# The tanh gelu of a gated layer computed from Square and Tanh, in a four-layer attention kernel

## The chip, the cores and the metric

The kernel runs on one core of a Trainium2 chip. The metric is the time of one execution on the device in microseconds; where one number is given for a kernel it is the median of its runs. A core has a tensor engine (TensorE, PE in the profile; PEld is its loading of weights), a vector engine (VectorE, DVE), a scalar engine (ScalarE, ACT) which also evaluates functions such as exp and gelu from tables, GpSimd (POOL) and SyncE (SP), which issues the DMAs here. Matrix products are written to PSUM banks of 128x512 fp32; operands lie in SBUF.

## What is computed

Four layers are run one after another on `x` (8 x 256 x 128) with a context of 8 x 512 x 96. Only the end of the first layer is touched by the change:

```python
h = h + _attention(_layer_norm(h, ln1_g, ln1_b), _layer_norm(h, ln1_g, ln1_b), wq1, wk1, wv1, wo1, bo1)
h = h + _attention(_layer_norm(h, ln2_g, ln2_b), context, wq2, wk2, wv2, wo2, bo2)
x = _layer_norm(h, ln3_g, ln3_b) @ w_ff1 + b_ff1
lin, gate = jnp.split(x, 2, axis=2)
h = h + lin * jax.nn.gelu(gate) @ w_ff2 + b_ff2
return h
```

Each attention has 16 heads. `gelu` is the tanh form, 0.5 u (1 + tanh(sqrt(2/pi) (u + 0.044715 u^3))). After this layer come a cross attention of one head over an "audio" projection of the context, a block of self attention, cross attention and an ungated layer with the erf gelu, and a cross attention with rotary positions. All arithmetic is fp32; some products are split into high and low parts.

## The kernel before

The eight batch elements are taken in two streams, `s` = 0 and 1, so the pair is passed four times. A pass consists of ten attention phases: `self0`, `cross0`, `self2`, `cross2` and `l3`, each for both streams. While one stream's attention runs, a chain of steps of the other stream (`mid0`, `mid1`, `mid2`, ...) is laid between its units. The tables `STEPS`, `PAIR` and `PACE` say which step comes at which unit; `run_rounds` writes each engine's instructions in that order, once for the program's "first" segment, once for the body of a loop of three passes, and once for the last pass. Nothing reorders them on the chip: each engine takes its own list in order and waits on semaphores where a line says so.

The gated layer is in the chain `mid1`, which runs beside `cross0` of stream 1 (for stream 0) and beside `self2` of stream 0 (for stream 1). Its steps are:

- `ln3`: TensorE transposes the normalised tokens `xhat`; ScalarE makes `xz` of it with gain and bias (`affine`, L1054); TensorE makes two gate products, `g0` and `g1` (L715), each of two blocks of 128x256. ScalarE applies `Gelu_apprx_tanh` with the bias column and writes `hidden` (L1124), and gives the bank back.
- `l0`, `l1`: TensorE makes the linear products (also L715); VectorE adds the bias and multiplies with `hidden` (L1527), and gives the bank back.
- `down`: TensorE multiplies `hidden` with `wff2` (`project_out`, L623). VectorE adds the result to `x` (L1405).

`g0`, `g1`, `l0` and `l1` of stream 0 all use one bank, `chain_bank`, so each product waits until the one before has been read. For stream 1, `g1` and `l1` use the spare bank, named `queries_m`. `fill_bank` is that wait. `idle_products` puts products without use into a bank ahead of some steps; `down` of stream 1 has four of them.

`table_for` (L1093) loads ScalarE's table ahead of need, by a probe of one column: for gelu ahead of `affine`, and for exp behind the fourth gelu. The attention needs exp: in `cross0`, for every unit, VectorE takes the maximum of the scores (`nmax`, L1707), ScalarE the exp (`probs`, L1233), TensorE transposes the probabilities (L553), and ScalarE and VectorE copy them in turns (L1034, L1728). Every second unit begins a head: ScalarE copies its queries to `t_hi` (L1034) and VectorE makes the rest `t_lo` (L1337). After every two heads, TensorE makes `heads_out` (L951) and transposes the inverse sums `rinv`; ScalarE copies that to `scale_t` (L1034) and VectorE multiplies (`scale_out`, L1740), the first operand being in the bank. In `self2`, VectorE takes maxima too, and writes them into the queries as shifts (L1714, L1715) ahead of the exps.

## Time and profile before

| | |
|---|---|
| median of 3 runs | 2287.76 us (2284.5 to 2293.73) |
| profiled execution, first to last instruction | 2278.0 us |
| TensorE busy | 1879.0 us (82%) |
| VectorE busy | 1333.5 us (59%) |
| ScalarE busy | 1205.6 us (53%) |
| GpSimd busy | 365.1 us (16%) |
| mean granted clock of TensorE | 0.948 of full speed |

The profile is of one execution. Of that execution only the span is recorded, from its first to its last instruction; the median is of whole executions. A row of a timeline gives start, duration, engine, line, operation and operands, and in brackets how long the engine had been idle and whose work ended that. Neighbouring rows that are alike are merged, and one fp32 product of TensorE appears as two instructions, so that `x4` at L715 is two blocks. Consecutive instructions of an engine overlap a little, so starts are closer together than durations add up to. A row of the chain gives start, duration and the piece of work which the end of the execution depended on then.

### The profile page before, as it was taken

The numbers are of one execution on the slowest core, as the hardware profiler recorded it, in microseconds if no ns is written. First come the engines' busy times: TensorE is split into PE (matmuls) and PEld (weight loads), VectorE is DVE, ScalarE is ACT, GpSimd is POOL, SyncE is SP. The second block draws the span as 40 slices with busy tenths as digits, with TensorE's granted clock in tenths as the row PEclk, the third lists the DMA queues.
The fourth block names the chain that finished last, engine by engine and source line by source line (L and its number), as shares of the span: only waits on it lengthen the run. The fifth ranks groups of instructions, "written<-read, shape, count | busy, mean of one in ns | idle before, by whom it ended". The sixth has DMA issues, their size and how long they took to land.

```text
span 2278.0 us, 41207 instructions
## 1 busy us (share of the span) xinstructions
PE 1879.0 (82%) x13471; PEld 1421.8 (62%) x13471; DVE 1333.5 (59%) x3255; ACT 1205.6 (53%) x2794; POOL 365.1 (16%) x835
## 2 busy tenths in 40 slices
PE   1889897788689988787878998878778898987887
PEld 1678666555477766555557777655556776765555
DVE  2667565763266756676236766666625675666742
ACT  1556453457465644356645655445665555543565
POOL 0000003422100001342210000143220000023321
PEclk7999999999899999999989999999899999999999
DMA  6000000000000000000000000000000000000000
GB/s 133 7 1 1 1 1 1 1 1 1 19 2 1 1 1 1 1 1 1 1 19 1 1 1 1 1 1 2 1 9 9 1 1 1 1 1 1 1 1 6
DMA packets 23860, 13.73 MB, mean 6 GB/s; under 512 B 9202, under 2 KB 23156, under 8 KB 23636
## 3 DMA queue, kind: packets, MB, share of 16 engines
q1 hardware_dynamic: 23636, 10.92, 2.1%
q8 instruction: 119, 1.95, 0.4%
q14 instruction: 105, 0.86, 0.1%
HBM read 9.86 MB, written 1.05 MB: 5 GB/s over the span
## 4 chain that ended last, share of the span: by engine, by line
PE 59%; DVE 22%; ACT 9%; issue 5%; POOL 2%; SPq 1%; DMA 1%; POOLq 0%; ACTq 0%; DVEq 0%
PE heads_out L951 9%; DVE nmax L1707 6%; PE turned L553 5%; PE chain_bank L623 4%; PE heads_out L890 4%; PE turned L877 3%; PE scores L483 3%; PE scores L485 3%; PE scores L484 3%; PE chain_bank L553 3%; PE scores L856 2%; PE heads_out L553 2%; PE chain_bank L483 2%; PE queries_m L483 2%; PE chain_bank L485 2%
## 5 line engine op out<-in xcount | busy, mean ns | idle before, releaser
L1707 DVE TENSOR_REDUCE nmax<-scores 128x1 f32<-128x512 f32 (+1 forms) x768 | 516.8, 685 | 153.4 <-PE scores L856 78.7
L1233 ACT ACTIVATE probs<-scores,nmax 128x256 f32<-128x256 f32 (+1 forms) x512 | 293.3, 578 | 43.1 <-DVE nmax L1707 41.3
L1249 ACT ACTIVATE probs_t<-turned 128x512 f32<-128x512 f32 x384 | 219.2, 597 | 123.1 <-PE turned L877 117.2
L951 PE MATMUL heads_out<-probs_t,v 128*64 128x256 f32 (+1 forms) x2560 | 257.9, 389 | 4.2 <-ACT probs_t L1259 3.2
L1834 POOL TENSOR_TENSOR rstd<-var_eps,minus_half 128x2 f32<-128x2 f32 x80 | 58.2, 728 | 1241.4 <-DVE var_eps L1378 1199.3
L553 PE MATMUL turned<-ident,probs 128*128 128x128 f32 x1536 | 234.7, 275 | 5.1 <-ACT probs L1233 4.5
L553 PEld LDWEIGHTS turned<-ident,probs 128*128 128x128 f32 x1536 | 188.9, 142 | 44.3 <-ACT probs L1233 11.1
L1909 POOL CAST q_mask<-q_t 32x256 fp32r<-32x256 f32 x384 | 159.2, 415 | 287.3 <-DVE q_t L1431 86.4
L877 PE MATMUL turned<-shifted_mask,k_t 128*128 128x256 f32 x768 | 177.1, 323 | 27.8 <-ACT probs_t L1249 23.9
L1034 ACT ACTIVATE t_hi<-queries_m 128x256 fp32r<-128x256 f32 (+1 forms) x256 | 98.3, 384 | 176.6 <-PE queries_m L485 175.8
L856 PE MATMUL scores<-k_t,q_mask 128*128 128x256 f32 (+1 forms) x512 | 171.8, 392 | 24.0 <-DVE nmax L1707 11.1
L951 PEld LDWEIGHTS heads_out<-probs_t,v 128*64 128x64 f32 (+1 forms) x2560 | 126.0, 119 | 87.3 <-issue 18.0
L877 PEld LDWEIGHTS turned<-shifted_mask,k_t 128*128 128x128 f32 x768 | 134.4, 207 | 68.3 <-ACT probs_t L1249 53.5
L1337 DVE TENSOR_TENSOR t_lo<-queries_m,t_hi 128x256 fp32r<-128x256 f32 (+1 forms) x256 | 107.0, 418 | 78.5 <-ACT t_hi L1034 76.3
L1034 ACT ACTIVATE scale_t<-heads_out 128x256 f32<-128x256 f32 x128 | 49.3, 385 | 186.7 <-PE heads_out L553 186.7
L1740 DVE TENSOR_TENSOR out_t<-heads_out,scale_t 128x256 f32<-128x256 f32 x128 | 54.4, 425 | 154.8 <-ACT scale_t L1034 154.8
L1034 ACT ACTIVATE probs_t<-turned 128x512 f32<-128x512 f32 x192 | 114.9, 599 | 52.8 <-PE turned L553 48.0
L1745 DVE COPY out_t<-heads_out 128x256 f32<-128x256 f32 x96 | 40.4, 421 | 173.8 <-PE heads_out L951 113.2
L1728 DVE COPY probs_t<-turned 128x512 f32<-128x512 f32 x192 | 130.8, 681 | 9.6 <-PE turned L553 9.5
L1921 POOL CAST shifted_mask<-q_t 32x256 fp32r<-32x256 f32 x256 | 102.0, 399 | 212.8 <-ACT q_t L1034 132.5
L483 PE MATMUL queries_m<-x_hi,m_hi 128*128 128x256 f32 (+1 forms) x256 | 95.2, 372 | 48.2 <-DVE t_lo L1337 29.2
L856 PEld LDWEIGHTS scores<-k_t,q_mask 128*128 128x128 f32 x512 | 88.3, 196 | 51.6 <-DVE nmax L1707 27.8
(337 smaller groups left out, 4054.9 us busy)
## 6 DMA issues: line engine op xcount, KB each, us to landing
...
```

The source lines that it names most:

```text
L483: nc.tensor.matmul(out, a_hi, b_hi, start=True, stop=False)
L485: return nc.tensor.matmul(out, a_hi, b_lo, start=False, stop=True)
L553: return nc.tensor.transpose(out, in_, ident[:, :])
L856: last = nc.tensor.matmul(bank[:, k * S:k * S + ph.keys], q_mask[:, h % 4, qb * P:(qb + 1) * P], k_t[s][:, h // 4, 0:ph.keys], start=True, ...
L877: last = nc.tensor.matmul(PT[n % 2][:, k * S:(k + 1) * S], k_t[ph.s][:, g, kb * P:(kb + 1) * P], shifted_mask[:, i, :], start=True, stop=True)
L951: last = nc.tensor.matmul(O[rows, 0:S], stationary, probs_t[:, h % ph.slots, kb, :], start=(kb == 0), stop=(kb == ph.kb - 1))
L1034: return nc.scalar.activation(out, in_, ACT.Copy, scale=scale)
L1233: last = nc.scalar.activation(out, src, ACT.Exp, bias=nmax[:, h * QB + qb:h * QB + qb + 1], accum_out=sums[:, qb, h:h + 1])
L1249: nc.scalar.activation(half_probs[:, v % ph.halves, :, :], bank[:, :].rearrange("p (k q) -> p k q", k=2), ACT.Exp).then_inc(sem["attention ...
L1707: nc.vector.tensor_reduce(out, src, AX.X, ALU.max, negate=True).then_inc(sem["attention_max"], 1)
L1728: nc.vector.tensor_copy(turned_place(ph, u), turned_in_bank(ph, 1)).then_inc(sem["attention_copied1"], 1)
L1909: signal(nc.gpsimd.tensor_copy(q_mask[rows, i, :], f32(q_t[ph.s][rows, g, :])), "attention_mask")
```

## The change

The gelu is no longer read from its own table. With u the gate with its bias, it is computed as 0.5 u (1 + tanh(c sqrt(2/pi) u (u^2 + 1/c))), c = 0.044715:

- ScalarE writes Square(u) to `gate` (four instructions of 128x256, in the place of the gelus), a part of `v` that is unused there, and signals `gelu_squared`; later one Tanh over 128x1024, in place, with the constant as its scale. Both `table_for` calls of this layer are gone.
- VectorE adds the bias to the gate products (`gate_x`, four of 128x256, L1532), and it is now VectorE that gives back the banks of `g0` and `g1`. One pass of 128x1024 makes the argument, (u^2 + 1/c) u (L1537). The products with `l0` and `l1` take `gate_x` in the place of gelu (L1545). A last pass of 128x1024, (tanh + 1) times `hidden` (L1553), stands ahead of the addition of `down`.
- TensorE's `down` waits for that last pass (`gelu_made`), not for the bank of `l1`.
- `wff2` is halved once at the start, on VectorE.

```diff
--- before.py
+++ after.py
@@ -27,6 +27,7 @@
 PROBS_SLOTS = 5
 EPS = 1e-5
 EPS_L2 = 1e-12
+GELU_CUBIC = 0.044715
 ENGINES = 5
 
 
@@ -399,6 +400,8 @@
         v_heads = {phase: [t[:, k * TB:(k + 1) * TB] for t in v_ones] for k, phase in enumerate(("self2", "cross2", "l3"))}
 
         hidden = [t[:, 0:4, :] for t in out_t]
+        gate_x = [t[:, 4:8, :] for t in out_t]
+        gate = [t[:, 3072:4096].rearrange("p (a q) -> p a q", a=4) for t in v]
         q_stack = [t[:, 0:4, :].rearrange("p a c -> p (a c)").rearrange("p (b h c) -> p b h c", b=QB, h=H)
                    for t in out_t]
         ctx_nat = [t[:, 0:2, :].rearrange("p a c -> p (a c)")[:, 0:TB * C].rearrange("p (b n) -> p b n", b=TB)
@@ -719,7 +722,7 @@
                     if IDLE_PRODUCTS.get((name, s, "down")):
                         fill_bank((name, s, "down"))
                         idle_products((name, s, "down"))
-                    pe.wait_ge(sem[bank_read((name, s, "l1"))], FILL[name, s, "l1"])
+                    pe.wait_ge(sem["gelu_made"], rank(s, name) + 1)
                     project_out(name, s, "down", 4, hidden[s], lambda j: wff2[:, j, :])
 
                     yield "x1_t"
@@ -1115,16 +1118,17 @@
                         value_copy(name, s, k)
                 elif name == "mid1":
                     yield "ln3"
-                    table_for(ACT.Gelu_apprx_tanh)
                     affine(name, s, "ln3", "ln3", "ln3g", "ln3b")
                     for r in range(2):
                         act.wait_ge(sem[filled((name, s, f"g{r}"))], FILL[name, s, f"g{r}"])
                         for k in range(2):
                             j = 2 * r + k
-                            last = nc.scalar.activation(hidden[s][:, j, :], bank_of((name, s, f"g{r}"))[:, k * S:(k + 1) * S],
-                                                        ACT.Gelu_apprx_tanh, bias=cols_of["bff1"][:, 4 + j:5 + j])
-                        last.then_inc(sem[bank_read((name, s, f"g{r}"))], 1)
-                    table_for(ACT.Exp)
+                            last = nc.scalar.activation(gate[s][:, j, :], bank_of((name, s, f"g{r}"))[:, k * S:(k + 1) * S],
+                                                        ACT.Square, bias=cols_of["bff1"][:, 4 + j:5 + j])
+                        last.then_inc(sem["gelu_squared"], 1)
+                    act.wait_ge(sem["gelu_argument"], rank(s, name) + 1)
+                    nc.scalar.activation(gate[s], gate[s], ACT.Tanh, scale=GELU_CUBIC * float(np.sqrt(2 / np.pi))
+                                         ).then_inc(sem["gelu_tanh"], 1)
                     yield "x1_t"
                     act.wait_ge(sem[filled((name, s, "x1_t"))], FILL[name, s, "x1_t"])
                     copy(x_hi[s][:, :], Y[:, 0:S]).then_inc(sem["x1_high"], 1)
@@ -1359,6 +1363,7 @@
             dve.wait_ge(sem["kept_loaded"], 16 * n_kept)
             for tile in (rows_of["bsa"][:, 0:D], rows_of["bcaq"][:, :]):
                 then(nc.vector.tensor_scalar(tile, tile, q_scale, None, ALU.mult), "setup_chain")
+            then(nc.vector.tensor_scalar(wff2[:, :, :], wff2[:, :, :], 0.5, None, ALU.mult), "setup_chain")
             for name in ("g1", "beta1"):
                 then(nc.vector.tensor_scalar(cols_of[name][:, :], cols_of[name][:, :], float(D) ** -0.5, None,
                                              ALU.mult), "setup_chain")
@@ -1518,6 +1523,19 @@
                     yield "hat"
                     normalised((name, s, "ln3"), xs)
                     add_row(s, "bff2")
+                    yield "ln3"
+                    for r in range(2):
+                        key = name, s, f"g{r}"
+                        dve.wait_ge(sem["gelu_squared"], 2 * rank(s, name) + r + 1)
+                        for k in range(2):
+                            j = 2 * r + k
+                            last = nc.vector.tensor_scalar(gate_x[s][:, j, :], bank_of(key)[:, k * S:(k + 1) * S],
+                                                           cols_of["bff1"][:, 4 + j:5 + j], None, ALU.add)
+                        last.then_inc(sem[bank_read(key)], 1)
+                    dve.wait_ge(sem[bank_read((name, s, "g0"))], FILL[name, s, "g0"])
+                    dve.wait_ge(sem[bank_read((name, s, "g1"))], FILL[name, s, "g1"])
+                    nc.vector.scalar_tensor_tensor(gate[s], gate[s], 1 / GELU_CUBIC, gate_x[s], op0=ALU.add,
+                                                   op1=ALU.mult).then_inc(sem["gelu_argument"], 1)
                     for r in range(2):
 
                         yield f"l{r}"
@@ -1526,9 +1544,14 @@
                             j = 2 * r + k
                             last = nc.vector.scalar_tensor_tensor(
                                 hidden[s][:, j, :], bank_of((name, s, f"l{r}"))[:, k * S:(k + 1) * S], cols_of["bff1"][:, j:j + 1],
-                                hidden[s][:, j, :], op0=ALU.add, op1=ALU.mult)
+                                gate_x[s][:, j, :], op0=ALU.add, op1=ALU.mult)
                         last.then_inc(sem[bank_read((name, s, f"l{r}"))], 1)
                     yield "down"
+                    dve.wait_ge(sem["gelu_tanh"], rank(s, name) + 1)
+                    dve.wait_ge(sem[bank_read((name, s, "l0"))], FILL[name, s, "l0"])
+                    dve.wait_ge(sem[bank_read((name, s, "l1"))], FILL[name, s, "l1"])
+                    nc.vector.scalar_tensor_tensor(hidden[s], gate[s], 1.0, hidden[s], op0=ALU.add, op1=ALU.mult
+                                                   ).then_inc(sem["gelu_made"], 1)
                     add_projected(name, s, "down")
 
                     yield "x1_lo"
```

TensorE, GpSimd and SyncE have the same instructions in the same order before and after. ScalarE's list of the program holds 33 rows of table loads before and 25 after; the lists hold the body of the loop once, so the eight rows are sixteen loads executed. Three places of the lists changed as follows. The first is ScalarE's list in the `mid1` chain of stream 0, beside `cross0`. `out_t` is the tile that holds `hidden`, `v` the one that holds `gate`. Before:

```order
L1034 ACTIVATE probs_t<-turned 128x4x128
L1093 ACT_TABLE_LOAD
L1093 ACTIVATE table_probe<-ident 128x1
L1054 ACTIVATE xz<-chain_bank,col_ln3b,col_ln3g 128x256
L1124 ACTIVATE out_t<-chain_bank,col_bff 128x256 x4
L1093 ACT_TABLE_LOAD
L1093 ACTIVATE table_probe<-ident 128x1
L1233 ACTIVATE probs,sums<-scores,nmax 128x512
L1034 ACTIVATE t_hi<-queries_m 96x256
L1233 ACTIVATE probs,sums<-scores,nmax 128x512
L1034 ACTIVATE probs_t<-turned 128x4x128
```

After:

```order
L1037 ACTIVATE probs_t<-turned 128x4x128
L1057 ACTIVATE xz<-chain_bank,col_ln3b,col_ln3g 128x256
L1126 ACTIVATE v<-chain_bank,col_bff 128x256 x4
L1130 ACTIVATE v<-v 128x1024
L1237 ACTIVATE probs,sums<-scores,nmax 128x512
L1037 ACTIVATE t_hi<-queries_m 96x256
L1237 ACTIVATE probs,sums<-scores,nmax 128x512
L1037 ACTIVATE probs_t<-turned 128x4x128
```

The loads and probes are gone, and Tanh stands ahead of the exp of the next unit and of `t_hi`. The second is VectorE's list at the same place. Before:

```order
L1707 TENSOR_REDUCE nmax<-scores 128x1 x2
L1728 COPY probs_t<-turned 128x4x128
L1337 TENSOR_TENSOR t_lo<-queries_m,t_hi 96x256
L1527 SCALAR_TENSOR_TENSOR out_t<-chain_bank,col_bff,out_t 128x256 x4
L1707 TENSOR_REDUCE nmax<-scores 128x1
L1733 RECIPROCAL inv<-sums 128x2x2
L1734 COPY rinv<-inv 128x256
L1740 TENSOR_TENSOR out_t<-heads_out,scale_t 128x256
L1405 TENSOR_TENSOR x<-chain_bank,x 128x256
```

After:

```order
L1730 TENSOR_REDUCE nmax<-scores 128x1
L1532 TENSOR_SCALAR out_t<-chain_bank,col_bff 128x256 x4
L1537 SCALAR_TENSOR_TENSOR v<-v,out_t 128x1024
L1730 TENSOR_REDUCE nmax<-scores 128x1
L1751 COPY probs_t<-turned 128x4x128
L1341 TENSOR_TENSOR t_lo<-queries_m,t_hi 96x256
L1545 SCALAR_TENSOR_TENSOR out_t<-chain_bank,col_bff,out_t 128x256 x4
L1730 TENSOR_REDUCE nmax<-scores 128x1
L1756 RECIPROCAL inv<-sums 128x2x2
L1757 COPY rinv<-inv 128x256
L1763 TENSOR_TENSOR out_t<-heads_out,scale_t 128x256
L1553 SCALAR_TENSOR_TENSOR out_t<-v,out_t 128x1024
L1410 TENSOR_TENSOR x<-chain_bank,x 128x256
```

The bias passes and the argument stand ahead of a maximum, a copy and `t_lo`; the last pass stands behind L1763, which is `scale_out` (L1740 before). The third is VectorE's list in `mid1` of stream 1, beside `self2`. Before:

```order
L1707 TENSOR_REDUCE nmax<-scores 128x2
L1527 SCALAR_TENSOR_TENSOR out_t<-chain_bank,col_bff,out_t 128x256 x2
L1707 TENSOR_REDUCE nmax<-scores 128x2
L1714 CAST out_t<-nmax 128x2x4
L1715 TENSOR_TENSOR out_t<-nmax,out_t 128x2x4
L1527 SCALAR_TENSOR_TENSOR out_t<-queries_m,col_bff,out_t 128x256 x2
L1405 TENSOR_TENSOR x<-chain_bank,x 128x256
L1707 TENSOR_REDUCE nmax<-scores 128x2 x2
```

After:

```order
L1532 TENSOR_SCALAR out_t<-chain_bank,col_bff 128x256 x2
L1532 TENSOR_SCALAR out_t<-queries_m,col_bff 128x256 x2
L1537 SCALAR_TENSOR_TENSOR v<-v,out_t 128x1024
L1730 TENSOR_REDUCE nmax<-scores 128x2
L1545 SCALAR_TENSOR_TENSOR out_t<-chain_bank,col_bff,out_t 128x256 x2
L1730 TENSOR_REDUCE nmax<-scores 128x2
L1737 CAST out_t<-nmax 128x2x4
L1738 TENSOR_TENSOR out_t<-nmax,out_t 128x2x4
L1545 SCALAR_TENSOR_TENSOR out_t<-queries_m,col_bff,out_t 128x256 x2
L1553 SCALAR_TENSOR_TENSOR out_t<-v,out_t 128x1024
L1410 TENSOR_TENSOR x<-chain_bank,x 128x256
L1730 TENSOR_REDUCE nmax<-scores 128x2 x2
```

The same passes are added, the four with the bias and the argument ahead of the first maximum, and the last behind the product with `l1`, with the two small shift passes (L1737, L1738) between the products.

## Rows read from the trace of the kernel before

**Rows 1.** the page: span, and busy time of each engine

```profile
span 2278.0 us, 41207 instructions
PE 1879.0 (82%) x13471; PEld 1421.8 (62%) x13471; DVE 1333.5 (59%) x3255; ACT 1205.6 (53%) x2794; POOL 365.1 (16%) x835
```

**Rows 2.** chain that ended last, stream 0, third pass: start us, us, what

```profile
1370.27 0.02 issue
1370.29 1.28 ACT L1093
...
1380.79 0.89 DVE out_t L1527 x2
```

**Rows 3.** timeline of ScalarE, stream 1, third pass: start us, us, operation [idle before]

```profile
1464.96 0.56 ACT L1054 ACTIVATE xz<-chain_bank,col_ln3b,col_ln3g 128x256 f32<-128x256 f32 x1 [0.45 <-PE chain_bank L553]
...
1469.22 0.84 ACT L1124 ACTIVATE out_t<-queries_m,col_bff 128x256 f32<-128x256 f32 x2 [0.87 <-PE queries_m L715]
1470.08 1.28 ACT L1093 ACT_TABLE_LOAD   x1
```

**Rows 4.** chain that ended last, stream 1, third pass

```profile
1465.58 1.90 PE chain_bank L715 x4
...
1473.12 2.06 PE chain_bank L623 x16
```

**Rows 5.** groups by line: xcount | busy us, mean ns

```profile
L1093 ACT ACT_TABLE_LOAD x64 | 82.1, 1283 | 1.1
```

**Rows 6.** timeline of TensorE, stream 0, third pass

```profile
1370.46 0.44 PE L553 MATMUL chain_bank<-ident,xhat 128*128 128x128 f32 x2 [0.93 <-DVE xhat L1384]
...
1386.06 1.95 PE L623 MATMUL chain_bank<-wff,out_t 128*128 128x128 f32 x16
```

**Rows 7.** timeline of ScalarE, stream 0, third pass

```profile
1371.69 0.55 ACT L1054 ACTIVATE xz<-chain_bank,col_ln3b,col_ln3g 128x256 f32<-128x256 f32 x1
...
1376.46 0.84 ACT L1124 ACTIVATE out_t<-chain_bank,col_bff 128x256 f32<-128x256 f32 x2 [2.16 <-PE chain_bank L715]
...
1378.72 0.67 ACT L1233 ACTIVATE probs<-scores,nmax 128x512 f32<-128x512 f32 x1
```

**Rows 8.** groups by line and shape, VectorE and ScalarE

```profile
L1259 ACT ACTIVATE probs_t<-turned 128x1024 f32<-128x1024 f32 x64 | 65.5, 1023 | 46.6 <-PE heads_out L951 41.6 <-PE turned L922 5.0
...
L1745 DVE COPY out_t<-heads_out 128x256 f32<-128x256 f32 x96 | 40.4, 421 | 173.8 <-PE heads_out L951 113.2 <-PE heads_out L890 60.5
...
L1337 DVE TENSOR_TENSOR wv_lo<-probs_t,wv_hi 128x1024 fp32r<-128x1024 f32 x1 | 1.2, 1224 | 2.5 <-ACT wv_hi L1034 2.5
...
L1361 DVE TENSOR_SCALAR row_bcaq<-row_bcaq 128x128 f32<-128x128 f32 x1 | 0.2, 227 | 0.0
```

**Rows 9.** timeline of VectorE, stream 1, third pass

```profile
1469.59 0.69 DVE L1707 TENSOR_REDUCE nmax<-scores 128x2 f32<-128x512 f32 x1 [5.10 <-PE scores L856]
...
1471.18 0.68 DVE L1707 TENSOR_REDUCE nmax<-scores 128x2 f32<-128x512 f32 x1
...
1472.19 0.87 DVE L1527 SCALAR_TENSOR_TENSOR out_t<-queries_m,col_bff,out_t 128x256 f32<-128x256 f32 x2
```

**Rows 10.** timeline of VectorE, stream 0, fourth pass

```profile
1931.45 0.42 DVE L1337 TENSOR_TENSOR t_lo<-queries_m,t_hi 96x256 fp32r<-96x256 f32 x1 [0.54 <-ACT t_hi L1034]
1931.79 0.86 DVE L1527 SCALAR_TENSOR_TENSOR out_t<-chain_bank,col_bff,out_t 128x256 f32<-128x256 f32 x2
```

**Rows 11.** timeline of VectorE, stream 0, third pass

```profile
1379.78 0.42 DVE L1337 TENSOR_TENSOR t_lo<-queries_m,t_hi 96x256 fp32r<-96x256 f32 x1 [0.50 <-ACT t_hi L1034]
...
1386.67 0.42 DVE L1740 TENSOR_TENSOR out_t<-heads_out,scale_t 128x256 f32<-128x256 f32 x1 [1.90 <-ACT scale_t L1034]
```

**Rows 12.** a window of stream 0: PE, PEld, DVE, ACT, POOL busy (x), PEclk

```profile
1374.30:1376.50 2.20, 2.15 (x5) 1.79 (x6) 0.00 (x0) 0.04 (x1) 0.00 (x0) 0.50 0.00 0
```

**Rows 13.** timeline of TensorE, stream 1, fourth pass

```profile
2018.13 1.13 PE L715 MATMUL chain_bank<-xz,wff 128*128 128x256 f32 x4 [0.66 <-ACT xz L1054]
...
2024.09 2.05 PE L623 MATMUL chain_bank<-wff,out_t 128*128 128x128 f32 x16 [0.60 <-DVE out_t L1527]
```

## Prediction, made before the changed kernel ran

> **What bounds the kernel now.** I read the page first, then the chain of waits at the places where the change acts, then the timelines of the engines there. TensorE is busy 1879.0 of the 2278.0 us of the profiled execution [rows 1]. All engines run hand-written orders, and TensorE takes its work in one fixed order, so whatever it waits for is lost for the layer steps and the attention together. The reader is to see that at both kinds of place TensorE stops for the gated layer, since its next instruction in the queue is a product of that layer. There are eight such places: `mid1` of stream 0 and of stream 1 in each of four passes. The profiled span is 2278.0 us and the median of the three runs 2287.76 us; the roughly 10 us between them lie outside the first and last instruction. I add the difference of the span to the median.
>
> At the place of stream 0, in the third pass, the chain runs through the first table load, then gelu, VectorE's product and TensorE in turn [rows 2]. The second table load isn't on that chain itself, but it delays the next exp, and with it `t_hi`, `t_lo` and the product behind them; in two passes of four that comes last. At the place of stream 1 no table load is on the chain: TensorE's transposes (under filler products) end after the first load, and ScalarE is idle for microseconds after the second; the chain goes by the product and the maxima to `down` [rows 3, 4].
>
> **What is taken away.** Sixteen of the 64 table loads of 1.283 us [rows 5]; eight belong to stream 0, and only those can give time back. The first is worth this: the transposes begin at 1370.46 and take 0.44 [rows 6], and ScalarE could start the affine step at 1370.94, with the 0.04 us that such a hand-over takes; it started at 1371.69 [rows 7]. That is 0.75 us. The second puts the exp 1.42 us behind the last gelu (1377.30 to 1378.72) [rows 7], and so is worth up to 1.4 us. For stream 1 both are worth nothing: the affine step still waited for TensorE there (0.45 us in this pass), and the second load has ScalarE's idle time over it [rows 3]. The 8 Tanh (1.02 us each by the exp of the same size [rows 8]) and 16 us fewer on ScalarE's busy time decide nothing by themselves.
>
> What a removed load is worth is also where a page speaks otherwise. The row shows no gap ahead of a load: in the chain the copy ahead ends at 1370.27, 0.02 us of issue follow, the load takes 1.28, and it ends at 1371.57 with the affine step begun at 1371.69 behind a probe of 0.20 that overlaps it [rows 2, 7]. The Trainium skill, "ScalarE: Activation LUTs", section "What ACT_TABLE_LOAD costs", counts about 1.38 us of drain on top of 1.283 us, 2.66 us for a switch. The load's length agrees with the trace, the drain isn't there. By the page the eight loads of stream 0 would give back about 21 us instead of 8.6 us and the sum below would be some 12 us lower; I go by the row.
>
> **What is added, with its price.** VectorE gets, in each place, four passes of 128x256 out of PSUM with a bias column and two of 128x1024 in SBUF. The nearest row for the first is the product it does there already, 0.89 us for two in the chain, 0.86 or 0.87 in other rows [rows 2, 9, 10]; a plain copy of the size is 0.421 us [rows 8], and with the 0.08 us by which neighbours overlap (a `t_lo` of 0.42 begun at 1931.45, the next pass at 1931.79 [rows 10]), two are 0.76. I take 0.86. The nearest for the second is a two-operand pass of exactly 128x1024 in SBUF: 1.22 us [rows 8]. So VectorE's busy time grows by 8 x (2 x 0.86 + 2 x 1.22) = 33 us. It has idle time there (5.10 us ahead of one maximum [rows 9]), but the question is who waits.
>
> **Stream 0, step by step** (third pass). The affine step comes 0.75 earlier. The bank of `g0` is now given back by VectorE, behind Square: + 0.04 + 0.86, so `g1` starts 0.15 later than before. TensorE's order is untouched: scores, transposes and `l0` follow. Square of `g1` ends 0.15 later than gelu did; then come one after another the two bias passes (0.04 + 0.86), the argument (0.04 + 1.22) and Tanh (0.04 + 0.93, its 1.02 less the overlap with the next). The exp queued behind Tanh thus starts 3.13 us behind Square where it started 1.42 behind gelu: 0.15 + 3.13 - 1.42 = 1.86 us late. `t_hi` is queued behind it, `t_lo` waits for `t_hi`, and the product with `l0` is queued behind `t_lo` on VectorE. `t_lo` began at 1379.78 [rows 11], so the product can begin at 1379.78 + 0.34 + 1.86 = 1381.98 instead of 1380.79 [rows 2]: 1.19 late, and `l1` with it. In the last pass, and in the first, the product had followed `t_lo` at once [rows 10]: 1.86 late. Then the second loss. `down` waited only for the `l1` product, long past when its turn came behind `heads_out`. Now it waits for the last pass over `hidden`, and in VectorE's order that pass stands behind `scale_out` of the attention, which waits for ScalarE's copy of the transposed `rinv`, the very product that TensorE does just ahead of `down`. `scale_out` began at 1386.67 [rows 11], `down` at 1386.06 [rows 6]; now down can begin at 1386.67 + 0.34 + 1.22 + 0.05 = 1388.28, 2.22 later, besides the shift. Sum: 1.19 + 2.22 = 3.41 us in two passes, 4.08 in two, **15.0 us** in all. What hid `scale_out` before was `down` itself, and that cover is gone.
>
> **Stream 1, step by step** (third pass). Gelu of `g1` ended at 1470.06, and `down` began at 1473.12: 3.06 us [rows 3, 4]. Now, counted from the end of Square: bias passes to 0.90, argument 0.94 to 2.16, then in order a maximum (0.61 at its pitch), the product `l0` (0.79), 1.01 us of the next maximum and the two small shift passes (1471.18 to 1472.19 [rows 9]), the product `l1` (0.87), a hand-over, the last pass (1.22), 0.05 to TensorE: 6.67 us. That is 3.61 us late. The maximum of 1469.59 used to fill the time ahead of `l0`; it is now behind the argument. The filler products wait for the bank of `l0`, and so are no cover but come late themselves. The other passes give 3.3 (first) and 3.6: **14.1 us**. Tanh (ready 3.2 us behind Square) is not late here.
>
> **Setup.** Halving `wff2` is one more pass in a chain that ends what TensorE waits for at the start. A 128x128 pass took 0.227 us [rows 8]; four times the columns takes between 0.4 and 0.7. I take 0.4. Sum so far: 15.0 + 14.1 + 0.4 = 29.5 us.
>
> **The granted clock.** Stream 0's idle pieces were followed by 0.50 of the clock (1.2 instead of 2.4 GHz) [rows 12]. Its price can be read at stream 1: from `g0` to `down` it took 7.54 us in the third pass, with a first product at 1.90 us, and 5.96 in the fourth, where the first took 1.13 [rows 4, 13]: 1.6 us for one such stretch. The change adds about 2 us of idle TensorE ahead of `down` in each place. I can't read from the trace whether each brings another stretch at 0.50. Bounds: 0 (the existing stretch only moves) and all eight, 13 us. I take four of eight, 6 us, since nothing in the rows leans to either end. Forecast: 29.5 + 6 = +35 us, **2323 us**.
>
> **Rivals.** (a) *It becomes free*, the other side: VectorE's new passes lie in its idle time, and only what table loads cost on the path is left: 4 x (0.75 + 1.4) = 8.6 us less, 2279 us, and some microseconds less still if the stretches at 0.50 go too. For it: 5.10 us of idle ahead of a maximum, 16 switches fewer. It decides from the point at which the last pass is done before `heads_out` ends; against it, that pass stands behind `scale_out` in VectorE's queue and cannot pass it. 0.04. (b) *Half is absorbed*: attention work that was ready fills TensorE behind the stalls, +15 to 18 us, 2304 us. Against it: TensorE has one order, nothing runs ahead; for it, some waits of the layer that follow (`xz`, `x_lo`) could be paid once. 0.09. (c) *A clock stretch at each place*: 29.5 + 13 = +42.5, 2330 us, a few more where a stretch costs more than 1.6. 0.17. (d) *The tables still switch*: Tanh could sit in another table than exp and bring two loads back, + 8 x 1.4 = 11 us at stream 0, 2334 us. Against it, the changed order holds no load around Square and Tanh at any of the places. 0.01. (e) *A switch costs more than its load*: if ScalarE also stood still around each load, for about as long again as the load takes, 8 x 1.28 = 10 us more would come back and the time would be 2313 us; the 0.02 us of issue ahead of the load speaks against it [rows 2]. 0.01. The page "ScalarE: Activation LUTs" of the Trainium skill, named above, would make this the rule. The forecast's own case has 0.68.
>
> **How the numbers follow.** The forecast's own spread is 2312 to 2332: 12 bias pairs on the path at 0.1 us less, the clock between two and six places. The range leaves out (a) and most of (b) below and reaches past (c) above: 2306 to 2339. Within 0.5% (11.4 us; about what a measurement of this kernel can tell from no change) are half of (a) and the thin end of (b): 0.05. Faster by more is (a) with the clock stretches gone: 0.02. Slower by more: 0.93.
>
> **What would show it.** Right: in the chain, at stream 0, the 128x1024 passes and Tanh between Square and the exp, `down` about 2 us behind the transposes of `rinv` and released by VectorE; at stream 1, `down` about 6.7 us behind the last Square, no table load in either place; VectorE + 33 us busy, ScalarE - 16 us. TensorE's busy time grows only by clock: much more of it at 0.50 speaks for (c). Wrong: `down` released by something else, or a 128x1024 pass much shorter than 1.2 us, or stream 1's delay under 2 us.

## The result, and the profile after

The changed kernel takes 2319.78 us (median of 4 runs, 2312.01 to 2322.69) against 2287.66 us (4 runs, 2284.5 to 2293.73): a ratio of 1.0142, with a 95% interval of 1.0115 to 1.0169. It is slower by 32 us (26 to 39 by the interval). The forecast was 2323 us and the range 2306 to 2339.

The page of the changed kernel, the lines that answer to [rows 1] and [rows 5]:

```profile
span 2319.4 us, 41248 instructions
PE 1898.3 (82%) x13471; PEld 1434.3 (62%) x13471; DVE 1365.7 (59%) x3304; ACT 1189.6 (51%) x2770; POOL 366.0 (16%) x835
L1096 ACT ACT_TABLE_LOAD  x48: 1283/1283/1283, 469.9 to 2278.7; - x48
L1537 DVE SCALAR_TENSOR_TENSOR v<-v,out_t x8: 1224/1226/1227, 256.1 to 2059.6; 128x1024 f32<-128x1024 f32 x8
L1553 DVE SCALAR_TENSOR_TENSOR out_t<-v,out_t x8: 1215/1220/1226, 267.6 to 2064.2; 128x1024 f32<-128x1024 f32 x8
L1130 ACT ACTIVATE v<-v x8: 1056/1056/1057, 257.4 to 2060.9; 128x1024 f32<-128x1024 f32 x8
```

The last four lines come from views of one line each; the three numbers behind the colon are the shortest, median and longest duration in ns. VectorE is busy 32.2 us more, ScalarE 16.0 us less, sixteen loads are gone. ScalarE became lighter and the kernel slower.

The pass that halves `wff2` stands in the chain at the start (start us, us, what):

```profile
42.90 0.44 DVE wff L1366
```

Stream 0, third pass. First the chain that ended last (start us, us, what), which answers to [rows 2]:

```profile
1393.91 0.85 ACT v L1126 x2
...
1394.78 0.89 DVE out_t L1532 x2
...
1395.77 1.24 DVE v L1537
...
1397.99 0.76 ACT probs L1237 x2
1398.75 0.28 ACT t_hi L1037
...
1399.05 0.42 DVE t_lo L1341
1399.47 0.79 DVE out_t L1545 x2
...
1400.31 1.13 PE chain_bank L718 x4
...
1403.58 2.46 PE heads_out L954 x16
1406.03 0.38 PE heads_out L556 x2
...
1406.44 0.39 ACT scale_t L1037
...
1407.19 1.23 DVE out_t L1553
...
1408.46 2.05 PE chain_bank L626 x16
```

Read from the top, this is the prediction's list: Square, bias, argument, (Tanh, 1397.03 to 1397.99, in the gap,) exp, `t_hi`, `t_lo`, the product with `l0`, `l1`; and then `heads_out`, the transposes of `rinv`, the copy, `scale_out` and the last pass, and `down` behind them. TensorE's timeline shows the three waits ([rows 6] before):

```profile
1388.83 1.13 PE L718 MATMUL chain_bank<-xz,wff 128*128 128x256 f32 x4 [0.66 <-ACT xz L1057]
1391.80 2.07 PE L718 MATMUL chain_bank<-xz,wff 128*128 128x256 f32 x4 [1.84 <-DVE out_t L1532]
...
1400.31 1.13 PE L718 MATMUL chain_bank<-xz,wff 128*128 128x256 f32 x4 [2.12 <-DVE out_t L1545]
...
1403.51 2.53 PE L954 MATMUL heads_out<-probs_t,v 128*64 128x256 f32 x16
...
1408.46 2.05 PE L626 MATMUL chain_bank<-wff,out_t 128*128 128x128 f32 x16 [2.06 <-DVE out_t L1553]
```

`heads_out` took 2.53 us here; at the full clock it takes 1.95. Windows of this stretch show why (from the left: from and to, length, busy us of PE, PEld, DVE, ACT and POOL with their instructions, granted clock as a share of full speed, DMA share, GB/s):

```profile
1392.00:1398.00 6.00, 6.00 (x18) 4.70 (x18) 3.10 (x5) 1.81 (x4) 0.00 (x0) 0.51 0.00 0
1400.00:1406.00 6.00, 5.69 (x28) 3.74 (x28) 2.20 (x6) 0.60 (x1) 0.00 (x0) 0.72 0.00 0
```

A clock of 0.50 is the lower of TensorE's two levels, 1.2 instead of 2.4 GHz; 0.72 is a mean of both. The first stretch at 0.50 was there before the change too; the second, behind the 2.12 us of idle ahead of `l1`, was not.

Stream 1, third pass, VectorE and then TensorE ([rows 9] and [rows 4] before):

```profile
1493.36 0.88 DVE L1532 TENSOR_SCALAR out_t<-queries_m,col_bff 128x256 f32<-128x256 f32 x2 [0.76 <-ACT v L1126]
1494.35 1.23 DVE L1537 SCALAR_TENSOR_TENSOR v<-v,out_t 128x1024 f32<-128x1024 f32 x1
1495.49 0.68 DVE L1730 TENSOR_REDUCE nmax<-scores 128x2 f32<-128x512 f32 x1
1496.09 0.87 DVE L1545 SCALAR_TENSOR_TENSOR out_t<-chain_bank,col_bff,out_t 128x256 f32<-128x256 f32 x2
...
1497.90 0.87 DVE L1545 SCALAR_TENSOR_TENSOR out_t<-queries_m,col_bff,out_t 128x256 f32<-128x256 f32 x2
1498.90 1.23 DVE L1553 SCALAR_TENSOR_TENSOR out_t<-v,out_t 128x1024 f32<-128x1024 f32 x1
```
```profile
1497.02 1.20 PE L566 MATMUL chain_bank<-wv_hi,wtext_hi 128*128 128x512 f32 x4 [1.59 <-DVE out_t L1545]
1500.18 3.68 PE L626 MATMUL chain_bank<-wff,out_t 128*128 128x128 f32 x16 [1.97 <-DVE out_t L1553]
```

VectorE has no pause of more than 0.13 us from 1493.36 to 1500.13, and TensorE waits for it twice, ahead of the filler products (L566) and ahead of `down`. `down` itself took 3.68 us here; at the full clock it takes 2.05.

### The profile page after: what moved, and what is told of

Same layout as the page of the kernel before. It is cut to its first block, busy times and chain, and to the rows that moved or that the text cites. A ratio compares the mean times of both kernels' runs of the same rounds, so it can differ in the third digit from the quotient of the medians.

```text
span 2319.4 us, 41248 instructions
## 1 busy us (share of the span) xinstructions
PE 1898.3 (82%) x13471; PEld 1434.3 (62%) x13471; DVE 1365.7 (59%) x3304; ACT 1189.6 (51%) x2770; POOL 366.0 (16%) x835
## 3 DMA queue, kind: packets, MB, share of 16 engines
q8 instruction: 119, 1.95, 0.3%
## 4 chain that ended last, share of the span: by engine, by line
PE 58%; DVE 24%; ACT 8%; issue 5%; POOL 2%; SPq 1%; DMA 1%; POOLq 0%; DVEq 0%; ACTq 0%
PE heads_out L954 9%; DVE nmax L1730 6%; PE turned L556 5%; PE chain_bank L626 5%; PE heads_out L893 4%; PE turned L880 3%; PE chain_bank L556 3%; PE scores L486 3%; PE scores L488 3%; PE scores L487 3%; PE scores L859 2%; PE heads_out L556 2%; PE chain_bank L486 2%; PE queries_m L486 2%; PE chain_bank L488 2%
## 5 line engine op out<-in xcount | busy, mean ns | idle before, releaser
L859 PE MATMUL scores<-k_t,q_mask 128*128 128x256 f32 (+1 forms) x512 | 173.8, 397 | 23.4 <-DVE nmax L1730 10.6
L1763 DVE TENSOR_TENSOR out_t<-heads_out,scale_t 128x256 f32<-128x256 f32 x128 | 54.3, 425 | 159.5 <-ACT scale_t L1037 159.5
```

What stands on the lines that cost most here:

```text
L859: last = nc.tensor.matmul(bank[:, k * S:k * S + ph.keys], q_mask[:, h % 4, qb * P:(qb + 1) * P], k_t[s][:, h // 4, 0:ph.keys], start=True, ...
```

## How the experiments are read

Two measures are used beside the ratio. **The places**: from the start of the transposes of `xhat` to the end of `down`, summed over the four passes of a stream. **Time at equal clock**: the profiled kernels differ in their share of half clock even from run to run. Over the 175 executions here whose span and clock are known, the span falls by 1.6 us for each 0.001 of mean granted clock, with each kernel's own level and a scatter of 1.35 us around the line. The level at a clock of 0.948 is meant to tell the waits apart from the clock. It is a fit, so differences of under 2 us between kernels of 5 runs say nothing. And it takes out only the mean clock: whether a stretch at 0.50 lies over work that others wait for or over work that nobody waits for stays in the level. The kernel before ran beside each group of experiments; its level was 2281.3 to 2282.3 each time, its mean clock 0.9461 to 0.9484, so a mean clock is compared with that of the same group where the difference is small.

| kernel | ratio to before | span at clock 0.948 | mean clock | places s0 | places s1 |
|---|---|---|---|---|---|
| before | 1 | 2281.8 | 0.9472 | 68.5 | 41.7 |
| after | 1.0142 | 2311.5 | 0.9447 | 94.2 | 59.9 |
| x1 before, no loads | 0.9918 | 2276.7 | 0.9557 | 60.4 | 38.1 |
| x2 last pass early | 1.0075 | 2302.4 | 0.9478 | 81.8 | 53.9 |
| x4 fillers | 1.0191 | 2315.6 | 0.9404 | 91.1 | 59.5 |
| x5 loads back | 1.0179 | 2317.0 | 0.9420 | 95.1 | 63.3 |
| x6 no last pass | 1.0064 | 2298.7 | 0.9478 | 80.3 | 52.4 |
| x7 load behind affine | 0.9992 | 2281.1 | 0.9491 | 64.4 | 43.8 |
| x8 stream 1 alone | 1.0125 | 2297.8 | 0.9416 | 69.6 | 59.7 |
| x9 stream 0 alone | 1.0102 | 2299.7 | 0.9443 | 89.6 | 43.3 |
| x10 halves | 1.0027 | 2288.5 | 0.9494 | 79.6 | 36.9 |
| x11 halves in idle time | 0.9978 | 2281.8 | 0.9496 | 71.3 | 42.7 |

The places (in us) hold the clock of the one profiled execution, the level in the third column only what the fit leaves of it. The ratio to the kernel before is taken from the runs beside it; its mean clock in the table is that of its 74 executions in the four groups.

## Experiment 1: the loads alone

The kernel before with the two `table_for` calls of `mid1` taken out, and Tanh in the place of the gelu (so the gate is tanh of it, and no other computation changes).

```diff
-                    table_for(ACT.Gelu_apprx_tanh)
                     affine(name, s, "ln3", "ln3", "ln3g", "ln3b")
...
-                                                        ACT.Gelu_apprx_tanh, bias=cols_of["bff1"][:, 4 + j:5 + j])
+                                                        ACT.Tanh, bias=cols_of["bff1"][:, 4 + j:5 + j])
                         last.then_inc(sem[bank_read((name, s, f"g{r}"))], 1)
-                    table_for(ACT.Exp)
```

> The kernel before, with only the table switches of this layer taken out: Tanh stands where gelu stood (so this layer's gate is computed as tanh, not as gelu), nothing else is changed. Queue theory: only stream 0 gives time back, 0.75 us ahead of the affine step and up to 1.4 us ahead of the exp in each of four passes; in the two passes where the product with l0 waited for TensorE and not for t_lo, only part of the second shows. Between -4 and -9 us against the kernel before; in the trace, the first gate product starts 0.66 us behind the transposes plus its affine step, stream 1 is unchanged. Rival, a switch costs 2.66 us (drain, from the Trainium skill's page ScalarE: Activation LUTs): about -21 us. Rival, the loads cost nothing on the path: within 2 us.

Measured: 2266.96 us, ratio 0.9918 (0.9895 to 0.9941): 18 us less, twice the prediction's 8.6 us. At equal clock it is 5.1 us; the rest is the clock, 0.9557 instead of 0.9472 (8.5 x 1.6 = 13.6 us). The 2.66 us that the Trainium skill, "ScalarE: Activation LUTs", section "What ACT_TABLE_LOAD costs", counts for a switch would have given 21 us here. That is near 18, and yet it isn't what happened. ScalarE's timeline of the third pass has the exp at 1363.57, right behind the pair that stands in the gelu's place,

```profile
1359.89 0.84 ACT L1123 ACTIVATE out_t<-chain_bank,col_bff 128x256 f32<-128x256 f32 x2 [1.22 <-PE chain_bank L715]
1362.84 0.84 ACT L1123 ACTIVATE out_t<-chain_bank,col_bff 128x256 f32<-128x256 f32 x2 [2.12 <-PE chain_bank L715]
1363.57 0.69 ACT L1231 ACTIVATE probs<-scores,nmax 128x512 f32<-128x512 f32 x1
```

0.73 us behind the start of that pair, where it was 2.26 behind in the kernel before (1376.46 to 1378.72 [rows 7]): 1.5 us for the load and its probe, and no more. So the 5.1 us lie where the queue theory put them (4 to 9), below the 8.6 us of the prediction's rival (a), and the surprise is that a few short waits less brought a fifth of the half-clock time less: 192 us of it in this trace, 237 in that of the kernel before (added up over windows of 1 us).

## Experiment 2: the loads back into the changed kernel

```diff
+                    table_for(ACT.Gelu_apprx_tanh)
                     affine(name, s, "ln3", "ln3", "ln3g", "ln3b")
...
+                    table_for(ACT.Exp)
                     act.wait_ge(sem["gelu_argument"], rank(s, name) + 1)
```

> The changed kernel with the two table loads put back where they stood: one ahead of the affine step, one between Square and Tanh (64 loads in all again, 16 more than the changed kernel). Queue theory: at stream 0 the first load makes the affine step late by 0.75 us again; the second lies in the 2.3 us that ScalarE stands idle ahead of Tanh, and at stream 1 both are hidden as before: 4 x 0.75 = +3 us against the changed kernel at the same mean clock. Rival, a switch costs ScalarE 2.66 us: 0.75 becomes about 2.1 at stream 0 and the second no longer fits into 2.3 us, together (2.1 + 0.4) x 4 = +10 us. Rival, the loads draw stretches of the clock at 0.50 with them (the kernel before without its loads ran 18 us less, where waits explain 6): +12 us more than the queue theory, +15.

Measured: 2331.4 us, ratio 1.0179 (1.0156 to 1.0201). At equal clock it is 5.5 us above the changed kernel; by the queue it should be 3. ScalarE's timeline (third pass of stream 0) settles the single switch:

```profile
1397.22 1.28 ACT L1096 ACT_TABLE_LOAD   x1
...
1404.30 0.84 ACT L1127 ACTIVATE v<-chain_bank,col_bff 128x256 f32<-128x256 f32 x2 [3.08 <-PE chain_bank L718]
1405.16 1.28 ACT L1096 ACT_TABLE_LOAD   x1
1406.45 0.20 ACT L1096 ACTIVATE table_probe<-ident 128x1 f32<-128x1 f32 x1
1407.42 1.06 ACT L1132 ACTIVATE v<-v 128x1024 f32<-128x1024 f32 x1 [0.77 <-DVE v L1539]
```

The second load starts 0.02 us behind Square, is over in 1.28, and Tanh still stands 0.77 us idle for VectorE: it starts 2.28 us behind Square's end, as in the kernel without the load (1394.75 to 1397.03). `l1` comes 13.31 us behind the transposes in three passes, 12.57 without the loads: 0.74, as reckoned. The rival by which the switch no longer fits into this idle time falls. The third rival, loads that bring 12 us of stretches with them, isn't borne out in that size: the mean clock was 0.9420 against 0.9447, 4 us, with 5 and 4 runs. The 2.5 us beyond the queue part are at the edge of what the fit can tell, and stay open.

## Experiment 3: the last pass

Two edits. In the first the last 128x1024 pass is left out, so the output lacks the factor tanh + 1; `down` waits for the `l1` product. In the second the pass stays, but stands right behind the `l` products in VectorE's list, ahead of the next maximum, `rinv` and `scale_out`.

```diff
-                    pe.wait_ge(sem["gelu_made"], rank(s, name) + 1)
+                    pe.wait_ge(sem[bank_read((name, s, "l1"))], FILL[name, s, "l1"])
...
-                    nc.vector.scalar_tensor_tensor(hidden[s], gate[s], 1.0, hidden[s], op0=ALU.add, op1=ALU.mult
-                                                   ).then_inc(sem["gelu_made"], 1)
```

> The changed kernel without the last 128x1024 pass over hidden (the factor tanh + 1 is left out of the output); down waits for the l1 product, as it did in the kernel before. Queue theory: at stream 0 down follows heads_out and the transposes of rinv at once, 2.06 us earlier; at stream 1 it comes one pass of 1.22 us earlier: 4 x (2.06 + 1.25) = 13 us less than the changed kernel at the same mean clock. The rival that down's wait only moves a stretch at 0.50: 13 us and 4 x 1.6 us, 19 us less. The rival that the pass isn't what down waits for: no change.

Measured: ratio 1.0064 (1.0045 to 1.0083), 2300.55 us; 12.8 us less than the changed kernel at equal clock, where 13 were expected. In medians it is 19 us less, as the mean clock was 0.9478 against 0.9447: that is the size of the rival by which the wait ahead of `down` carries stretches at 0.50 with it.

```diff
-                    yield "down"
                     dve.wait_ge(sem["gelu_tanh"], rank(s, name) + 1)
...
                                                    ).then_inc(sem["gelu_made"], 1)
+                    yield "down"
```

> The changed kernel with the last 128x1024 pass moved ahead in VectorE's list: right behind the products with l0 and l1, ahead of the maximum, the inverse sums and scale_out. Queue theory: at stream 0, down starts right behind the transposes of rinv (idle 2.06 us before it goes), the pass itself being hidden by heads_out; stream 1 is unchanged since nothing stood between there. 4 x 2.06 = -8 us against the changed kernel, some 3 us more if the stretches at half the clock that lay over down go with the idle time: +20 to +24 us against the kernel before. Rival, the clock alone: the idle time goes but the stretches stay, and the difference to the changed kernel stays at 8 us or less. Rival, the pass is bound by its own length wherever it stands: no gain, +32.

Measured: 2306.1 us, ratio 1.0075 (1.0048 to 1.0101); 17 us above the kernel before, where 20 to 24 were expected. It is 9.1 us less than the changed kernel at equal clock, with 8 expected, and 14 us less in medians, again with a mean clock of 0.9478. At stream 0 the idle ahead of `down` is gone: 5.92 us from `l1` to `down` in all four passes instead of 8.15. So the pass costs nothing there where it is early, and 2.2 us where it queues behind `scale_out`; its length isn't what stream 0 pays. What is left of the 5.92 against 4.35 at full clock is the second stretch at 0.50, over `heads_out`, which stayed in all four passes (and in three of four without the pass): it doesn't come from the wait ahead of `down`. Another one does go with that wait: `down` itself, 3.58 us in two passes of stream 0 of the changed kernel, takes 1.95 us in all four passes of both kernels. The 0.0031 of mean clock that both gained would be 5 us; with the changed kernel's four runs between 0.943 and 0.948 that is likely and not shown.

## Experiment 4: fillers ahead of `down`

If stretches at 0.50 come from the new idle time ahead of `down`, products without use in it could avert them. `IDLE_PRODUCTS` got eight for `down` of stream 0 and ten instead of four for stream 1.

```diff
-    ("mid1", 1, "ln3"): 4, ("mid1", 1, "down"): 4, ("mid1", 1, "text_t"): 9, ("mid1", 1, "m1_t"): 11,
+    ("mid1", 1, "ln3"): 4, ("mid1", 0, "down"): 8, ("mid1", 1, "down"): 10, ("mid1", 1, "text_t"): 9, ("mid1", 1, "m1_t"): 11,
```

> The changed kernel with filler products in TensorE's idle time ahead of down: eight at stream 0 (none before) and ten instead of four at stream 1. They put no wait on anything and end at about the time at which the last pass does. Clock theory: part of the time lost is half the clock brought on by this idle time; down, which took 3.58 to 3.79 us in four of eight places, then takes 2.05 everywhere, and some 5 us come back, with more if the stretches ahead of down were brought on by it too. Queue theory: none of the 29.5 us of the queues comes back, so not more than 8. If the fillers bring nothing, the stretches come from the idle time ahead of l1 or from elsewhere.

Measured: 2330.37 us, ratio 1.0191 (1.0166 to 1.0215), 10.6 us more than the changed kernel, 4.1 of them at equal clock too; where these 4.1 lie, no run shows. The fillers did what they are for: `down` takes 2.05 us at all eight places.

```profile
1411.97 2.10 PE L566 MATMUL chain_bank<-wv_hi,wtext_hi 128*128 128x512 f32 x8
1414.28 2.05 PE L626 MATMUL chain_bank<-wff,out_t 128*128 128x128 f32 x16 [0.21 <-DVE out_t L1553]
```

But half-clock time over the whole execution rose from 266 to 287 us. At stream 1 `g0` took 2.07 or 2.08 us in all four passes, a product that needs 1.13 at full clock and took 1.13 in two passes of the changed kernel. So stretches came elsewhere, and the expectation that some 5 us come back with `down` at full clock falls. The test says that these fillers didn't save the clock term, they raised it; it doesn't say by what.

## Experiment 5: one stream at a time

The kernel before, with the change for one stream only. In these the bias pass multiplies by 0.5 (and Tanh's scale is doubled) instead of halving `wff2`.

```diff
+                    if s == GELU_STREAM:
+                        affine(name, s, "ln3", "ln3", "ln3g", "ln3b")
...
+                                                            ACT.Square, bias=cols_of["bff1"][:, 4 + j:5 + j])
...
+                                                               cols_of["bff1"][:, 4 + j:5 + j], 0.5, ALU.add, ALU.mult)
```

In a first pair the name that held the stream's number was one that the program fills with a table later on, so the condition was never met and both programs were the kernel before. What they were expected to show, and what they are good for:

> The kernel before with the change at stream 1 alone (wff2 is not halved; the bias pass multiplies by 0.5 instead). Queue theory: the prediction's 14.1 us, or the 13.4 us that the eight spans from g0 to down show in the two traces: +13 to +14 us against the kernel before at the same mean clock, and nothing at stream 0. If the two streams' losses hang together (a late stream 1 gives time back in stream 0 or takes more), this and the kernel with stream 0 alone don't add up to the changed kernel's 29 us at the same clock.

> The kernel before with the change at stream 0 alone (the bias pass multiplies by 0.5, wff2 is not halved). Queue theory: the prediction's 15.0 us against the kernel before at the same mean clock. If the second stretch at 0.50, which the trace after shows over heads_out at all four places of stream 0 and the trace before doesn't, belongs to the change there and not to the mean clock: 22 us by the spans from g0 to down, and the mean clock lower than with stream 1 alone by about 0.003 to 0.004.

Measured: ratios 1.0005 (0.999 to 1.002) and 1.0000 (0.9988 to 1.0011), 64 loads in each trace. They say nothing on the streams; they show that the same program in another file lands within 0.05%, and at equal clock within 0.2 us (2281.8 and 2281.6 against 2281.8), which is how far the fit can be trusted with 11 runs each. The pair as meant:

> The kernel before with the change at stream 1 alone (the bias pass multiplies by 0.5, wff2 is not halved); this time the change is really there: 56 loads, Square and Tanh in mid1 of stream 1. Queue theory: the prediction's 14.1 us, or the 13.4 us of the eight spans from g0 to down: +13 to +14 us against the kernel before at the same mean clock. If the two streams' losses hang together, this and the kernel with stream 0 alone don't add up to the changed kernel's 29 us at the same clock.

> The kernel before with the change at stream 0 alone (the bias pass multiplies by 0.5, wff2 is not halved), this time really there. Queue theory: the prediction's 15.0 us against the kernel before at the same mean clock. If the second stretch at 0.50, which the trace after shows over heads_out at all four places of stream 0 and the trace before doesn't, belongs to the change there: 22 us by the spans from g0 to down.

Measured, stream 1 alone: 2309.11 us, ratio 1.0125 (1.0102 to 1.0149), +16.0 us at equal clock. Stream 0 alone: 2308.38 us, ratio 1.0102 (1.0076 to 1.0129), +17.9 at equal clock. Each is 2 to 3 us above its term of the forecast (14.1 and 15.0), and together 33.9 where both at once cost 29.7. Four microseconds less when both streams are late: they are absorbed somewhere, or are what the fit can't tell; no run shows which. In medians it is more striking, since 27 and 26 us against the kernel before of those runs (2282.27) would add up to 53 and not 32; but that is mostly the clock, which fell from 0.9484 in the runs of the kernel before beside them to 0.9416 with stream 1 alone and 0.9443 with stream 0 alone, and no further with both (0.9447). The traces confirm that the other stream's places hardly move (69.6 and 43.3 us, 68.5 and 41.7 before). And they show that the second stretch belongs to the change at stream 0: with stream 0 alone `heads_out` is under it in three passes of four and the places are 21.1 us longer (22 expected in that case), with stream 1 alone in none.

Stream 0 alone also separates the two parts of the delay behind `l1`. In three passes `down` begins 8.15 us behind `l1`, in the fourth 6.58. That pass, on TensorE:

```profile
1969.65 1.95 PE L958 MATMUL heads_out<-probs_t,v 128*64 128x256 f32 x16
1971.53 0.44 PE L557 MATMUL heads_out<-ident,rinv 128*128 128x128 f32 x2
1974.03 2.05 PE L627 MATMUL chain_bank<-wff,out_t 128*128 128x128 f32 x16 [2.06 <-DVE out_t L1570]
```

`heads_out` ran at full clock, 1.95 us. 4.35 before, 6.58 with `scale_out` and the last pass in the way (+2.23, forecast 2.22), 8.15 with the second stretch as well (+1.57, where the prediction had 1.6 for one stretch).

## Experiment 6: is there a form that costs nothing?

Three attempts at the places' own terms. First, one line of the kernel before moved: the load behind the affine step, beside the `g0` product.

```diff
-                    table_for(ACT.Gelu_apprx_tanh)
                     affine(name, s, "ln3", "ln3", "ln3g", "ln3b")
+                    table_for(ACT.Gelu_apprx_tanh)
```

> The kernel before with one line moved: the first table load stands behind the affine step instead of ahead of it, so that it lies beside the g0 product (2 us), for both streams. Queue theory: the affine step of stream 0 starts 0.75 us earlier in four places, nothing at stream 1: 3 us less than the kernel before at the same mean clock, and the table load costs nothing there. If the affine step needs a load of its own under the old table the gain is gone. Clock rival: TensorE's idle time ahead of g0 falls from 1.39 to 0.66 us, as in the kernel without loads (whose mean clock was 0.009 higher); if this idle time is what brought the stretches at 0.50 there, 10 to 12 us more, 13 to 15 us less in all.

Measured: 2280.41 us, ratio 0.9992 (0.9975 to 1.0009), 0.7 us less at equal clock. `g0` starts 1.09 us behind the transposes instead of 1.83 in all four passes, and stream 0's places are about 4 us shorter, but the whole isn't measurably faster; the 3 us expected lie inside the interval, the 13 to 15 of the clock rival don't. At equal clock 2 us of the 3 are missing with 12 runs, so what is won at a place isn't always won for the whole; where it was lost, no run shows.

Second, stream 0 by halves: Square, bias, argument and Tanh of `g0` lie beside the `g1` product, the factor tanh + 1 goes onto x/2 ahead of the `l` products, and `down` waits for nothing new. Stream 1 keeps the gelu from its table, with the load behind the affine step.

```diff
+                            act.wait_ge(sem["gelu_argument"], r + 1)
+                            nc.scalar.activation(gate[s][:, 2 * r:2 * r + 2, :], gate[s][:, 2 * r:2 * r + 2, :], ACT.Tanh,
+                                                 scale=2 * GELU_CUBIC * float(np.sqrt(2 / np.pi))).then_inc(sem["gelu_tanh"], 1)
...
+                        for r in range(2):
+                            half = slice(2 * r, 2 * r + 2)
+                            dve.wait_ge(sem["gelu_tanh"], r + 1)
+                            nc.vector.scalar_tensor_tensor(gate[s][:, half, :], gate[s][:, half, :], 1.0,
+                                                           gate_x[s][:, half, :], op0=ALU.add,
+                                                           op1=ALU.mult).then_inc(sem["gelu_made"], 1)
```

> A form in which the new passes lie in time that both engines have: stream 0 computes the gelu by Square and Tanh in halves (bias, argument 128x512, Tanh 128x512 of g0 lie beside the g1 product), and the factor tanh + 1 is multiplied with x/2 ahead of the l products, so that hidden is made by the l products' own passes and down waits for nothing new; stream 1 keeps the gelu from its table, with the load behind the affine step. Queue theory: the affine step 0.75 us earlier, the exp behind Tanh 0.6 to 0.8 us later than in the kernel before, so product l0 about where it was, and down at its old place: within 3 us of the kernel before at the same mean clock, instead of the 15 us of stream 0. If it is the added VectorE time itself that costs and not the order: + 10 us or more. If less table loading raises the clock by itself: 5 to 10 us under the kernel before.

Measured: 2286.79 us, ratio 1.0027 (1.0014 to 1.004), +6.7 us at equal clock, twice the bound expected. VectorE's timeline has the reason: from the second bias pass to the `l0` product it doesn't pause. `t_hi` is ready on ScalarE at 1380.07, but `t_lo` starts only at 1380.97, with VectorE's queue, and the `l0` product behind it.

```profile
1376.86 0.88 DVE L1546 TENSOR_SCALAR out_t<-chain_bank,col_bff 128x256 f32<-128x256 f32 x2 [2.31 <-ACT v L1128]
1377.77 0.69 DVE L1550 SCALAR_TENSOR_TENSOR v<-v,out_t 128x512 f32<-128x512 f32 x1
1378.38 1.48 DVE L1556 SCALAR_TENSOR_TENSOR v<-v,out_t 128x512 f32<-128x512 f32 x2
...
1381.30 0.86 DVE L1567 SCALAR_TENSOR_TENSOR out_t<-chain_bank,col_bff,v 128x256 f32<-128x256 f32 x2
1383.45 0.88 DVE L1567 SCALAR_TENSOR_TENSOR out_t<-chain_bank,col_bff,v 128x256 f32<-128x256 f32 x2 [1.29 <-PE chain_bank L719]
```

The rows also show two idle pieces, 2.31 and 1.29 us, that fit the two passes of L1556. Third, therefore, each of them moved into one of these:

```diff
+                            if r == 0:
+                                factor(s, 0)
...
+                            if r == 1:
+                                factor(s, 1)
                             dve.wait_ge(sem["gelu_made"], r + 1)
```

`factor(s, r)` is the pass by tanh + 1 over half `r`.

> The kernel with halves, and one thing more: the two passes by tanh + 1 (128x512, 0.69 us each) are moved to where VectorE stands idle, the first ahead of the bias pass of g1 (2.31 us idle there in the kernel with halves), the second between the l products (1.29 us idle). Queue theory: in the kernel with halves VectorE works without a break from the bias pass of g1 at 1376.86 to the l0 product at 1381.30, while t_hi is there at 1380.07; the product can now begin at about 1380.45, 0.85 us earlier, in four places: 3.4 us less than the kernel with halves at the same mean clock, which leaves about 3 us above the kernel before. If the late l1 is also what puts heads_out under a stretch at 0.50 (12.4 us behind the transposes in the kernel with halves with a stretch, 11.3 in the kernel before without), the l1 product at 11.6 us tells on which side it falls: with the stretch gone up to 6 us less. If VectorE's queue isn't what holds the product, it stays at 1381.30.

Measured: 2280.18 us (12 runs) against 2286.13 (17 runs), ratio 0.9978 (0.9964 to 0.9992): 0.2% faster than the kernel before, and 6.7 us less than with halves at equal clock. 3.4 us were expected from the queue and up to 6 more from the clock. The mean clock is the same in both (0.9494 and 0.9496), so the 3.3 us beyond the queue are not in the mean; `heads_out` lost a stretch of 1.58 us in three passes, as said below, which would explain them if the stretches came back in places where less waits for TensorE. That isn't shown. VectorE in the third pass:

```profile
1371.45 0.69 DVE L1487 SCALAR_TENSOR_TENSOR v<-v,out_t 128x512 f32<-128x512 f32 x1 [0.69 <-ACT v L1132]
...
1376.29 0.42 DVE L1354 TENSOR_TENSOR t_lo<-queries_m,t_hi 96x256 fp32r<-96x256 f32 x1 [0.43 <-ACT t_hi L1038]
1376.63 0.86 DVE L1572 SCALAR_TENSOR_TENSOR out_t<-chain_bank,col_bff,v 128x256 f32<-128x256 f32 x2
1377.42 0.68 DVE L1487 SCALAR_TENSOR_TENSOR v<-v,out_t 128x512 f32<-128x512 f32 x1
```

and TensorE behind it:

```profile
1377.55 1.13 PE L719 MATMUL chain_bank<-xz,wff 128*128 128x256 f32 x4 [1.15 <-DVE out_t L1572]
...
1379.75 1.95 PE L955 MATMUL heads_out<-probs_t,v 128*64 128x256 f32 x16
```

The product begins 10.61 us behind the transposes instead of 11.49 (0.88, expected 0.85), `t_lo` waits for ScalarE again, and `l1` finds TensorE idle for 1.15 us instead of 2.00. `heads_out` now runs at full clock in all four passes, and `down` begins 4.35 us behind `l1`; with halves it was 5.93 in three of four. It beats the kernel before only by the mean clock, 0.9496 against 0.9461 in the runs beside it; at equal clock the two are even. Stream 0's places are 2.8 us longer than in the kernel before, stream 1's 1.1 longer.

One more edit wasn't run on the chip: letting VectorE's bias pass run beside Square instead of behind it. Both would read one PSUM bank at the same time. The queue theory put 10 us on it, so the 0.9 us behind each Square are a price that stays untested, and whether a second bank for `g` would pay stays open.

## Why the prediction was right, and where it wasn't

- **The affine step, right.** 0.75 us forecast; `g0` starts 1.09 us behind the transposes instead of 1.83, 0.74.
- **`g1`, right.** 0.15 late against the transposes forecast, 0.18 measured (4.07, 3.89).
- **The product and `l1` of stream 0, right in the mechanism, a little small.** 1.19 and 1.86 us late forecast for two passes each, 6.1 in all; `l1` came 12.57 us behind the transposes in every pass, where it was 10.50, 11.28, 11.26 and 10.32: 2.07, 1.29, 1.31 and 2.25, 6.9 in all. The equality of the four shows the new bound: VectorE and ScalarE's order, no longer what differed between the passes.
- **`down` behind `scale_out`, right.** 2.22 forecast, 2.23 at full clock (experiment 5), and 9.1 us in all when the pass is moved (experiment 3; 8.9 forecast for the four places).
- **Stream 1, right in the mechanism.** 6.67 us from Square's end to `down` forecast, 6.85 measured in the third pass (1493.33 to 1500.18). The addends as the prediction lists them make 6.75 with a hand-over of 0.04, so one overlap was taken off unsaid. From `g0` to `down` the passes lost 3.48, 2.18, 3.97 and 3.76 us; in the second a stretch at 0.50 over `g0` went at the same time. The term was 14.1, these sum to 13.4. In the first and the fourth pass `g0` ran at the same clock before and after, and these lost 3.48 and 3.76 where 3.3 and 3.6 were forecast.
- **Setup, right.** 0.4 us forecast, 0.44 in the chain (L1366).
- **The sum of the waits, right, with some luck.** 29.5 us forecast, 29.7 at equal clock. The places' own terms, 6.9 and 4 x 2.23 at stream 0 and 13.4 at stream 1, make 29.2. But each stream alone costs more than its term (17.9 for 15.0, 16.0 for 14.1), and what made up for that when both were changed, the prediction did not know of.
- **The clock, near in size, with half of the picture.** Four stretches of 1.6 us were put on the idle time ahead of `down`, 6 us. The measured share is 2.4 us by the result (32.1 less 29.7) and 4 by the mean clock (0.9447 against 0.9472 in later runs of the kernel before). In the trace `down` did run in part at 0.50 at six places of eight (7.6 us more than 2.05 each), and experiment 3 makes it likely that some 5 us go with that wait. What the prediction missed is a second stretch over `heads_out`, at all four places of stream 0. It priced the longer wait ahead of `l1` only as waiting. Experiment 3 shows that this stretch isn't `down`'s, and experiment 5 that it comes with the change at stream 0. That it follows the wait ahead of `l1` is likely and not shown: in experiment 6 it went when that wait fell from 2.00 to 1.15 us, but it was also absent behind 2.21. With both, the places hold 43.9 us more in the trace, 14 above the waits, and by that trace rival (c), one at each place, was nearer. That the whole moved by less is because there was less at 0.50 elsewhere, which nobody forecast; this part of the agreement is luck.
- **The 10 us outside the span, wrong.** The prediction took the difference between the span of 2278.0 and the median of 2287.76 us to lie outside the first and last instruction. In every run only 1.7 to 1.9 us lie there (2321.32 with a span of 2319.4). The profiled execution of the kernel before was simply faster than the three timed ones. Adding the difference to the median was right all the same, since the term was the same on both sides.
- **The rivals.** (a) and (b) are refused by the result, whose interval is 26 to 39 us, and so is the 42.5 of (c) as a whole; (d) by the 48 loads, none of which stands between Square and exp; (e) and the rule of the page "ScalarE: Activation LUTs" of the Trainium skill by experiment 2. What speaks for them at first sight, the 18 us of experiment 1, is mostly the clock.
